# A gated-delta recurrence in a decoder layer: two matmuls of each chunk's fourth block issued three times

### Which function is being tuned?

```python
def step(S, ins):
    qt, kt, vt, at, bt = ins
    err = jnp.einsum('bhvk,bhk->bhv', S, kt) - vt
    Sn = at[..., None] * S - bt[..., None, None] * err[..., None] * kt[:, :, None, :]
    ot = jnp.einsum('bhvk,bhk->bhv', Sn, qt)
    return (Sn, ot)
...
_, oT = jax.lax.scan(step, S0, (tm(q), tm(k), tm(v), tm(a), tm(beta)))   # 512 steps, 8 heads, S is 128 x 128
```

### What does the change do?

In the fourth block of each chunk (i == 3) that still has a later block to prepare, `dots_first(kept_back, 0, HALF // 2)`, two matmuls, is called twice more behind its first call, with the same operands and the same PSUM destination. Chunks 0 to 14 have this call, chunk 15 has not. Nothing else is changed, and no semaphore is counted up or waited for that was not before.

```diff
+        WARM = {3: 2}
...
                 kept_back = NB * o + (0, 3, 5, 6)[i]
                 if i > 0 and kept_back < NBLK:
                     dots_first(kept_back, 0, HALF // 2)
+                    if i in WARM:
+                        for _ in range(WARM[i]):
+                            dots_first(kept_back, 0, HALF // 2)
                 if i == 1 and o + 1 < NCH:
                     later_gram(o + 1, 1, m // 2 + 3)
                 if m + 1 < NBLK:
                     errors_turned(m)
...
                 elif kept_back < NBLK:
                     dots_first(kept_back, HALF // 2, HALF)
```

### What did one profiled run look like?

The page is one execution under the profiler, slowest core; times in us unless marked ns, Lnnn a source line. Parts: engine busy times, 40 slices in busy tenths (PEclk is TensorE's granted clock), DMA queues, the critical chain, the costliest instruction groups (busy, mean ns, idle before and its releaser), DMA issues.

```text
span 729.3 us, 11934 instructions; the slowest of 8 cores (712.2 to 729.3 us)
## 1 busy us (share of the span) xinstructions
PE 602.2 (83%) x3688; PEld 404.6 (55%) x3688; DVE 485.3 (67%) x1377; ACT 322.9 (44%) x816; POOL 326.6 (45%) x883
## 2 busy tenths in 40 slices
PE   3999878878888888898888869786686897899997
PEld 0433367766777777687777743363453445463333
DVE  4698287898888889878888965447694155660111
ACT  1666623555535555554555415325525651712111
POOL 5022176788877778787777730050070702000000
PEclk9999988999999999999999969998689999888888
DMA  3112400000000000000000007052000002630600
GB/s 90 51 58 64 146 1 1 2 1 1 2 1 1 1 2 1 1 1 3 1 1 2 1 0 202 1 195 73 1 1 11 2 1 84 241 131 25 235 1 9
DMA packets 12639, 30.03 MB, mean 41 GB/s; under 512 B 2544, under 2 KB 9328, under 8 KB 10272
## 3 DMA queue, kind: packets, MB, share of 16 engines
q1 hardware_dynamic: 12576, 29.26, 12.5%
HBM read 29.13 MB, written 0.13 MB: 40 GB/s over the span
## 4 chain that ended last, share of the span: by engine, by line
PE 43%; DVE 23%; POOL 15%; ACT 11%; issue 7%; DMA 0%; POOLq 0%; DVEq 0%; ACTq 0%; SPq 0%
PE PS L1559 5%; PE PS L1171 5%; DVE scratch L1666 4%; PE PS L1181 4%; PE PS L1142 3%; PE PS L1447 3%; DVE scratch L1918 3%; DVE PS L1694 2%; PE PS L1538 2%; PE PS L1272 2%; PE PS L1066 2%; POOL scratch L462 2%; PE PS L1492 2%; POOL scratch L618 2%; ACT scratch L790 2%
## 5 line engine op out<-in xcount | busy, mean ns | idle before, releaser
L1117 PE MATMUL PS<-scratch 128*128 128x128 f32 x512 | 74.5, 280 | 2.4 <-DVE scratch L1685 1.6
L1117 PEld LDWEIGHTS PS<-scratch 128*128 128x128 f32 x512 | 67.5, 196 | 4.7 <-issue 1.9
L1066 PE MATMUL PS<-xT,scratch 128*128 128x512 f32 x128 | 60.2, 617 | 4.1 <-ACT betaT L741 2.1
L1694 DVE TENSOR_TENSOR PS<-scratch,PS 128x96 f32<-128x96 f32 (+1 forms) x192 | 52.4, 273 | 11.8 <-POOL scratch L605 0.7
L1682 DVE TENSOR_TENSOR scratch<-PS,scratch 128x512 f32<-128x512 f32 x64 | 43.9, 686 | 24.1 <-issue 19.3
L1153 PE MATMUL PS<-ident,scratch 128*128 128x128 f32 x126 | 27.5, 301 | 37.6 <-DVE scratch L1746 36.9
L1666 DVE SCALAR_TENSOR_TENSOR scratch<-PS,cw,scratch 128x511 f32<-128x511 f32 (+2 forms) x72 | 48.4, 740 | 13.7 <-ACT scratch L761 13.3
L798 ACT ACTIVATE scratch<-PS 128x256 f32<-128x256 f32 x63 | 24.4, 387 | 57.4 <-PE PS L1153 57.0
L1142 PE MATMUL PS<-scratch 128*128 128x72 f32 x252 | 41.8, 289 | 9.7 <-ACT scratch L798 4.2
L1142 PEld LDWEIGHTS PS<-scratch 128*128 128x128 f32 x252 | 34.5, 198 | 19.6 <-issue 19.6
L1066 PEld LDWEIGHTS PS<-xT,scratch 128*128 128x128 f32 x128 | 23.9, 194 | 38.3 <-issue 29.5
(11 more groups left out here) (281 smaller groups left out, 1570.5 us busy)
## 6 DMA issues: line engine op xcount, KB each, us to landing
scratch<-w_gate_up SPq DMA_DIRECT2D x10, 1024.0 KB, 9.2
scratch<-w_qkva SPq DMA_DIRECT2D x32, 128.0 KB, 2.1
kept<-w_gate_up SPq DMA_DIRECT2D x4, 1024.0 KB, 6.4
scratch<-w_down SPq DMA_DIRECT2D x10, 128.0 KB, 8.8
kept<-w_o SPq DMA_DIRECT2D x1, 1024.0 KB, 9.8
kept<-slots SPq DMA_DIRECT2D x1, 1024.0 KB, 5.1
KQ<-w_gate_up SPq DMA_DIRECT2D x1, 1024.0 KB, 5.6
VO<-w_gate_up SPq DMA_DIRECT2D x1, 1024.0 KB, 5.0
```

Of the source, the lines that this page charges most:

```text
L1066: ins = nc.tensor.matmul(PS[:, bank, :], wh[:, u % RING, k, :], xT[:, k, :], start=(k == 0), stop=(k == KT - 1))
L1117: ins = nc.tensor.matmul(PS[:, DOT_FIRST[m % 2], :].rearrange("p (a t s) -> p a t s", t=C, s=HALF)[:, :, :, s], pick[:, s, :], own_block[: ...
L1694: return nc.vector.tensor_tensor(out=out, in0=from_half[:, :, t0 - s0:t1 - s0], in1=err.unsqueeze(2).to_broadcast([P, NP, t1 - t0, HALF]), ...
```

### How long did it take before?

| | |
|---|---|
| time, median of 3 runs | 725.14 us (724.53 to 725.95) |
| profiled execution: its own time | 731.08 us |
| its span, slowest core (core 1) | 729.3 us |
| spans of cores 0 to 7 | 725.7, 729.3, 728.9, 725.6, 712.2, 716.4, 727.6, 726.5 us |
| mean granted TensorE clock of cores 0 to 7 | 0.923, 0.919, 0.92, 0.924, 0.952, 0.948, 0.921, 0.929 |
| TensorE busy (core 1) | 602.2 us, 83% |
| VectorE busy (core 1) | 485.3 us, 67% |
| chain that ended last, by engine | PE 43%, DVE 23%, POOL 15%, ACT 11%, issue 7% |

### Faster or slower?

Faster: a run takes 1.0% less time than it did.

| | before | after |
|---|---|---|
| time, median (range) | 724.84 us (724.07 to 725.95, 4 runs) | 718.23 us (716.19 to 719.08, 4 runs) |
| ratio, 95% interval | | 0.990 (0.988 to 0.992) |
| profiled execution: time, span of the slowest core | 731.08, 729.3 us | 718.28, 716.4 us |
| spans of cores 0 to 7 | see above | 709.6, 710.0, 708.2, 712.7, 716.4, 711.8, 714.8, 715.0 us |
| recurrence, median of 8 cores (range) | 332.9 us (330.4 to 333.1) | 325.6 us (324.4 to 325.7) |

The recurrence is taken from the start of the first to the start of the last transpose of the errors (`errors_turned`). A group of state matmuls takes 1.99 us at the higher clock; "long" means over 2.2 us, and "a fall" is a drop of the granted clock from 1.00 to 0.50 that makes a group long, a steady one in chunks 1 to 14. One line came in above, so L1171 is now L1172, L1153 is L1154 and L1117 is L1118.

The account below looks back on a forecast made before the run. VectorE was taken to set the time in each chunk's last block, TensorE in the next. Two to three clock falls saved, 3.1 to 4.7 us, taken as 3.6 us, gave 721.5 us, range 717.0 to 725.5 us.

Parts of the forecast that it names:

- Where the extra work goes: In each chunk's last recurrence block, eight more records, about 0.9 us, fit TensorE's 1.8 us idle time; nothing waits for them.
- What is gained: TensorE's clock, falling to 1.2 GHz behind that idle time in some chunks, slowing the state's matmuls; a fall costs about 1.57 us.
- How many falls: In the slowest core's recurrence, two to three falls saved, 3.1 to 4.7 us; 3.6 us was taken.
- That some falls may stay: In the recurrence, some clock falls may remain despite the extra work, one reason for taking 3.6 us.
- Later stages: Behind the recurrence: its earlier end shifts them against the clock's falls, about 728 us; slower by over 0.2% had chance 0.12.

### Why was the prediction right about the cause and too low about the size?

**Where the extra work goes: right.** The prediction said that the eight extra records, about 0.9 us, fit into an idle time of 1.8 us that TensorE spends waiting for VectorE, and that nothing on the path waits for them. The idle time before the transposes of the errors, where VectorE is awaited, went from 1.78 to 0.90 us, and a chunk without a fall of the clock stayed at 20.85 to 20.87 us.

**What is gained: right.** The prediction looked for the gain in TensorE's clock, which fell from 2.4 to 1.2 GHz right behind that idle time in some chunks. That is the main cause, and it was shown: before, 4 of the 15 groups of state matmuls (L1171) on every core took 2.9 to 3.7 us instead of 1.99; after, none did. The recurrence, from the first to the last transpose of the errors, shrank from 332.9 to 325.6 us (medians of 8 cores), and the time from 724.84 to 718.23 us, a ratio of 0.990 (0.988 to 0.992). The place of the work counts: one call more instead of two left a recurrence of 329.4 to 329.9 us on four cores and 332.4 and 332.6 us on two when it stood in the fourth block, and of 332.1 to 334.7 us, with four or five falls on each core, when it stood in an idle time of 0.67 us in the second block.

The Trainium skill (TensorE: Matmul & The Clock Gate, section "HAM oscillation — how this bites in real kernels") describes a kernel whose TensorE drops to the lower clock in the waits between its bursts and starts each burst slow, and advises an order of work that keeps TensorE busy. This trace agrees in kind, with shorter waits than the about 3 to 5 us that are given there: the falls came behind 1.78 us of idle time, and behind chunk 0 none came with 0.90 us.

**How many falls: wrong, and this is the step that failed.** The prediction counted two to three falls at 1.57 us, 3.1 to 4.7 us, and took 3.6 us because some might stay and the first chunk is unlike the others. The price of a steady fall (chunks 1 to 14) was right: chunks with one last 22.4 to 22.6 us and most others 20.86. The count was not, although the prediction had noted up to three or four falls on other cores: every core had four, three steady ones and chunk 0's. The slowest core, core 1, had two more than the two that were counted, one in chunk 0 and one near the end of the recurrence:

```profile
115.42 0.69 PE L1153 MATMUL PS<-ident,scratch 128*128 128x128 f32 x2 [2.46 <-DVE scratch L1746]
...
117.57 3.71 PE L1171 MATMUL PS<-scratch 128*128 128x128 f32 x16
...
138.92 0.44 PE L1153 MATMUL PS<-ident,scratch 128*128 128x128 f32 x2 [1.78 <-DVE scratch L1746]
...
413.73 0.44 PE L1153 MATMUL PS<-ident,scratch 128*128 128x128 f32 x2 [1.79 <-DVE scratch L1746]
...
415.21 3.54 PE L1171 MATMUL PS<-scratch 128*128 128x128 f32 x16
```

Chunk 0's, which had no price of its own in the prediction's sum, was the dearest on this core: from the transposes of its fourth block to those of the next chunk's it took 23.50 us (138.92 - 115.42) with the fall and 20.87 without, 2.63 us more, because there the clock was already low in the transposes (0.69 us instead of 0.44) and the dots ahead of the state matmuls. Three steady falls and this one make 3 x 1.57 + 2.63 = 7.34 us, against the 7.3 us by which the recurrence shrank. The sum holds for this core and three more, where chunk 0's fall cost 2.4 to 2.7 us. On the other four it cost 1.3 to 1.7 us, and three of these spent 0.4 to 0.7 us more than after the change in the earlier blocks of chunk 0, where nothing was added. With the extra work in chunk 0 alone the median recurrence was 330.1 us; with it in the later chunks alone, 327.0 us.

**That some falls may stay: hardly.** In the two profiled executions of the full change, 239 of the 240 groups of state matmuls were at full speed; the one that was not stood in chunk 0, where 1.57 us of idle time are left.

**Later stages: no loss of that size.** The prediction feared that an earlier end of the recurrence would shift the later stages against the clock's falls, to 728 us. In a second pair of profiled executions, both on one chip, the stages behind the recurrence took 286.6 us with the change and 284.3 without (medians of 8 cores), but 288.4 against 288.5 us at most. On that chip the time fell by 6.85 us (721.70 to 714.85 us) and the recurrence by 7.4 us. So a small part of the gain may be given back in the later stages; one execution of each kernel does not show how much, and why these stages differ was not tried.

**What stays open.** An idle time of 1.78 us was followed by a fall in 3 of 14 steady chunks on each core, three to five chunks apart, not in all of them. With one extra call instead of two, 1.34 us of idle time, four cores of six (two more were slowed by a clock of 0.81) had two steady falls and two kept three. The length of the idle time alone does not decide it: the 1.57 us that the two calls leave in chunk 0 were followed by a fall on 2 of 24 cores in three executions, the shorter 1.34 us of the steady chunks in 14 of 84 cases. The runs show that 0.90 us was short enough here, and not what picks the chunk. Nor can they part the shorter idle time from the added work in that same place, since one makes the other.

### What carries over to other kernels?

Where TensorE waits for another engine and then works on the critical path, look at the first matmuls behind the wait in every repetition and on every core, not at the mean clock of a stretch: a few that take 3.3 instead of 2.0 us are clock falls, and their number times the difference in period is the most that filling the wait is worth. Fill with work that ends before the wait does, and put it into the wait that the falls follow; one call of the same work in a smaller wait elsewhere gained nothing. Price the first repetition by itself, since here it held the dearest of the slowest core's four falls.

### What did the runs show that was not expected?

A third granted clock, 0.81, appears beside 1.00 and 0.50, above all in the later stages, and it does not follow the kernel. In the profiled execution before it lasted 105.9 us on core 1 and not at all on cores 4 and 5, whose stages behind the recurrence took 282.0 and 283.2 us against 295.6 to 297.3 on the other six. After, it lasted 26.8 to 63.2 us; in the second pair of executions 19.1 to 30.5 us, with and without the change; on another chip, with four variants of the change, 100 us or more on nearly every core. So single profiled executions of one kernel can lie far apart for a reason that has nothing to do with a change (slowest spans of 729.3 and 721.7 us for the kernel before in two executions), and the recurrence, which the 0.81 seldom touched, was the better measure.

The Trainium skill (TensorE: Matmul & The Clock Gate, section "Seeing it yourself") tells of a peak-current limit that takes a whole die to 13/16 of the clock, 0.81, while three or more of its cores run dense matmuls. The number agrees.
